# Choosing the rows of eight experts: one expert at a time, three bits a round, inside the expert passes

## The chip, the cores and the metric

The kernel runs on one core of a Trainium2 chip. The time is device microseconds of one execution, the median of several runs. A core has TensorE (PE, matmuls), VectorE (DVE), ScalarE (ACT), GpSimd (POOL) and SyncE (SP, which here issues DMA transfers); each has a queue of its own, executed in order, and the queues wait for each other by semaphores.

## The reference

A block of gated cross attention is followed by a gated mixture of experts. The second half is what matters here, for N = 8192 tokens of 256 values, E = 8 experts, two experts a token:

```
logits = xf @ router_w.T ; probs = softmax(logits) ; topw, topi = top_k(probs, 2)
topw = topw / (topw.sum(-1) + 1e-6)
capacity = int(1.25 * N / E)                      # 1280 tokens an expert
order = lexsort((-fw, fe))                        # per expert, heaviest first, ties by token
keep = rank < capacity                            # the others are dropped
eo = (silu(disp @ wg) * (disp @ wu)) @ wd         # 256 -> 1024 -> 256, per expert
out[token] += eo[slot] * weight
x = x + tanh(g_ffn) * out
```

Of each expert only the 1280 heaviest tokens are worked on; among equal weights the earlier token wins. The kernel needs the set of these tokens, in any order of slots.

## The kernel before

`attention` runs first and leaves `wsel` [128, 8, 64]: for each expert the weight of token t*128 + p, negative or zero where the token did not choose it. `experts` then has two stages.

**The choice.** `wsel` goes to DRAM and comes back as `wall`, so that 16 partitions hold the weights of one expert (lines 1162 and 1165). Thirty rounds, one bit each, build for all experts at once the largest threshold that at least 1280 weights reach: DVE counts (L1462, one instruction that compares 512 weights and adds up), PE adds over the 16 partitions (L1276), DVE sets the bit (L1480, L1485). Twelve rounds also hold a quarter of the low weights of expert 0 (L1474). Then DVE and PE find, for all experts, which weights lie above and which are equal to the threshold, and give every kept token a position (L1489 to L1527, with the matmuls of `ranks`). For one expert at a time the positions become a list of tokens: `slot_rhs` and eight `hot_group`s of 8 token tiles build one-hot matrices on DVE, `slot_sums` multiplies them on PE (64 matmuls), `slot_indices` makes the row numbers. The list of expert 0 is made before the passes, that of expert e+1 in the passes of expert e.

**The passes.** An expert has five passes (q = 0 to 4) of 256 slots. Weights and activations are each split into a high and a low 16-bit part, so a product is three matmuls. In a pass PE runs `up(0)`, `up(1)` (24 matmuls each), the transposes of the next pass (`slots_to_columns`), `down` of the pass before (48 matmuls), `up(2)`, `up(3)`; groups of `slot_sums` stand behind `down`, `up(2)` and `up(3)`. ACT computes `sg` (Silu) and the high halves. DVE computes for each m = 0 to 3 `hs` (L1619) and `hl` (`hidden_low`, L1596), once a pass `zl` (`tokens_low`, L1579), `y` (`weigh`, L1605), `wsc` (`slot_weights`, L1587), and in q = 0 to 2 a third of the next expert's low weights (`split_low`, L1454). POOL gathers rows two passes ahead and adds results to DRAM. SP loads the weights of the next expert. `down` of a pass needs that pass's last `hl`; `up(m)` needs `sg` and `hs` of two groups earlier, because `ps_g` and `ps_u` have two banks.

Of the kernel before, what the change touches and what calls it, by code (L numbers as in the profile page):

```python
# [19 lines left out]
P = 128  # L20
# [973 lines left out]
OH = 8  # L994
OHG = T // OH
OHC = 3
# [12 lines left out]
def experts(nc, dram, wsel, wts, ident, raw):  # L1009

    out_rows, rows = dram["out_rows"], dram["rows_flat"]
    BITS = range(29, -1, -1)

    with ExitStack() as es:
# [10 lines left out]
        wall = sb("wall", [P, N // HD])  # L1025
        junk = sb("junk", [P, N // HD], F16)
        cnt = sb("cnt", [P, 1], F16)
        cand = sb("cand", [P, 1], I32)
        low = [sb(f"low{n}", [P, 1], I32) for n in range(2)]
        inc = [sb(f"inc{n}", [P, 1], I32) for n in range(2)]  # L1030
        blk = sb("blk", [P, E, HD], F16)
        tri = sb("tri", [P, P], F16)
        ones = sb("ones", [P, P], F16)
        ones32 = sb("ones32", [P, P])
        tmask = sb("tmask", [T, T], F16)
        esel = sb("esel", [P, E])
        thr_k = sb("thr_k", [P, E])
        thr = sb("thr", [P, E])
        gt = sb("gt", [P, E, T], F16)
        eq = sb("eq", [P, E, T], F16)  # L1040
        kept = sb("kept", [P, E, T], F16)
        keq = sb("keq", [P, E, T], F16)
        inrank = sb("inrank", [P, E, T], F16)
        before = sb("before", [T, E, T], F16)
        ngt = sb("ngt", [P, E])
        need = sb("need", [P, E])
        pos_i = sb("pos_i", [P, E, T], I32)
        tile_i = sb("tile_i", [P, E, T], I32)
        pin = sb("pin", [P, E, T])
        jin = sb("jin", [P, E, T])  # L1050

        slot_p = sb("slot_p", [P, P], F16)
        slot_j = sb("slot_j", [P, SLOTS])
        tok_t = sb("tok_t", [P, T])
        part = sb("part", [P, 1])
        spare = sb("spare", [P, 1])
        pe_x = sb("pe_x", [P, T])
        je_x = sb("je_x", [P, T])
        hot = [sb(f"hot{n}", [P, OH, P], F16) for n in range(2)]
        hits = sb("hits", [P, T, SLOTS], F16)  # L1060
        rhs = [sb(f"rhs{n}", [P, T, 2 * SLOTS], F16) for n in range(2)]
        lst = sb("lst", [P, 2 * SLOTS])
# [32 lines left out]
        w_out = sem("w_out")  # L1095
        w_in = sem("w_in")
        counted = sem("counted")
        summed = sem("summed")
        stepped = sem("stepped")
        inc_set = sem("inc_set")  # L1100
        low_set = sem("low_set")
        keq_done = sem("keq_done")
        wl_quarter = sem("wl_quarter")
        thr_k_done = sem("thr_k_done")
        thr_mm = sem("thr_mm")
        thr_done = sem("thr_done")
        gt_done = sem("gt_done")
        eq_done = sem("eq_done")
# [3 lines left out]
        gtot_mm = sem("gtot_mm")  # L1112
        route = sem("route")
        rhs_step = sem("rhs_step")
        list_step = sem("list_step")
        rhs_done = sem("rhs_done")
# [22 lines left out]
        CONSTS = 19  # L1139
# [15 lines left out]

        block = es.enter_context(nc.Block())

        @block.sync
        def _(sp):

            wflat = dram["wflat"]
# [23 lines left out]
        def _(pool):  # L1185
            fl = dict(allow_small_or_imprecise_dtypes=True)
            sel = nc.gpsimd.affine_select
            nc.gpsimd.memset(blk[:], 1.0).then_inc(cp, 1)
            nc.gpsimd.memset(tri[:], 1.0).then_inc(cp, 1)
            nc.gpsimd.memset(ones[:], 1.0).then_inc(cp, 1)  # L1190
            nc.gpsimd.memset(ones32[:], 1.0).then_inc(cp, 1)
            nc.gpsimd.memset(tmask[:], 1.0).then_inc(cp, 1)
            nc.gpsimd.memset(esel[:], 0.0).then_inc(cp, 1)
            nc.gpsimd.memset(low[0][:], 0).then_inc(cp, 1)
            nc.gpsimd.memset(cand[:], 1 << BITS[0]).then_inc(cp, 1)
            pool.wait_ge(cp, 8)

            sel(out=blk[:], in_=blk[:], compare_op=ALU.is_ge, fill=0.0, base=0,
                pattern=[[-HD, E], [0, HD]], channel_multiplier=1).then_inc(cp, 1)
            pool.wait_ge(cp, 9)  # L1200
            sel(out=blk[:], in_=blk[:], compare_op=ALU.is_ge, fill=0.0, base=HD - 1,
                pattern=[[HD, E], [0, HD]], channel_multiplier=-1).then_inc(cp, 1)
            sel(out=esel[:], in_=esel[:], compare_op=ALU.not_equal, fill=1.0, base=0,
                pattern=[[-HD, E]], channel_multiplier=1).then_inc(cp, 1)
            nc.gpsimd.memset(zero[:], 0.0).then_inc(cp, 1)
# [3 lines left out]
            pool.wait_ge(cp, 13)  # L1209
            sel(out=tmask[:], in_=tmask[:], compare_op=ALU.is_ge, fill=0.0, base=-1,  # L1210
                pattern=[[1, T]], channel_multiplier=-1).then_inc(cp, 1)
            pool.wait_ge(cp, 14)
            nc.gpsimd.iota(slot_p[:], [[1, P]], base=0, channel_multiplier=0, **fl).then_inc(cp, 1)
            nc.gpsimd.iota(slot_j[:], [[1, SLOTS]], base=-int(KEPT), channel_multiplier=0, **fl).then_inc(cp, 1)
            nc.gpsimd.iota(tok_t[:], [[1, T]], base=1, channel_multiplier=0, **fl).then_inc(cp, 1)
            nc.gpsimd.iota(part[:], [[0, 1]], base=0, channel_multiplier=1, **fl).then_inc(cp, 1)
            nc.gpsimd.iota(spare[:], [[0, 1]], base=N + P, channel_multiplier=1, **fl).then_inc(cp, 1)
# [54 lines left out]
        def _(pe):  # L1272
            pe.wait_ge(cp, CONSTS)
            for k in range(len(BITS)):
                pe.wait_ge(counted, k + 1)
                nc.tensor.matmul(ps_i[:, 0:1], blk[:].rearrange("p e g -> p (e g)"), cnt[:],  # L1276
                                 start=True, stop=True).then_inc(summed, 1)

            pe.wait_ge(thr_k_done, 1)
            nc.tensor.matmul(ps_i[:, 0:E], ones32[:], thr_k[:], start=True, stop=True).then_inc(thr_mm, 1)  # L1280

            def ranks(mask, k):

                for e in range(E):
                    last = nc.tensor.matmul(ps_u[k][0:T, e:e + 1], mask[:, e, :], ones[:, 0:1], start=True, stop=True)
                last.then_inc(tot_mm, 1)
                pe.wait_ge(bef_done, k + 1)
                nc.tensor.matmul(ps_g[k][:], tri[:], mask[:].rearrange("p e t -> p (e t)"), start=True, stop=False)
                nc.tensor.matmul(ps_g[k][:], ones[0:T, :], before[:].rearrange("p e t -> p (e t)"),
                                 start=False, stop=True).then_inc(rank_mm, 1)  # L1290

            pe.wait_ge(gt_done, 1)
            nc.tensor.matmul(ps_y[0][:], ones[:], gt[:].rearrange("p e t -> p (e t)"), start=True,
                             stop=True).then_inc(gtot_mm, 1)
            pe.wait_ge(eq_done, 1)
            ranks(eq, 0)
            pe.wait_ge(route, 4)
            ranks(kept, 1)

            def slot_sums(e, ep, g, bank_free):  # L1300

                if g == 0:
                    pe.wait_ge(rhs_done, e + 1)
                    if bank_free:
                        pe.wait_ge(list_step, 3 * e - 2)
                pe.wait_ge(hot_done, OHG * e + g + 1)
                for k in range(OH):
                    t = g * OH + k
                    last = nc.tensor.matmul(ps_i[:, 0:2 * SLOTS], hot[g % 2][:, k, :], rhs[ep][:, t, :],  # L1309
                                            start=(t == 0), stop=(t == T - 1))  # L1310
                last.then_inc(hot_used, 1)
                if g == OHG - 1:
                    pe.wait_ge(hot_used, OHG * (e + 1))
                    pe.sem_inc(lst_mm, 1)

            for g in range(OHG):
                slot_sums(0, 0, g, False)
# [28 lines left out]
            def down(nn, par, ep):  # L1346

                pe.wait_ge(hl_done, PAIRS * (nn + 1))
                if due(nn - 1):
                    pe.wait_ge(y_done, nn - 1)  # L1350
                for c in range(CH):
                    terms = [(hx, w, f) for f in range(FC)
                             for hx, w in ((hh[par], wh[ep]), (hl[par], wh[ep]), (hh[par], wl[ep]))]
                    for k, (hx, w, f) in enumerate(terms):
                        a = 2 * GW + f * D
                        last = nc.tensor.matmul(ps_y[par][:, c * D:(c + 1) * D], hx[:, f, c * P:(c + 1) * P],  # L1356
                                                w[:, a:a + D], start=(k == 0), stop=(k == len(terms) - 1))
                last.then_inc(y_mm, 1)

            slots_to_columns(0, 0)  # L1360

            def next_slots(e, ep, g):

                if g < OHG and later(e):
                    slot_sums(e + 1, 1 - ep, g, True)
# [79 lines left out]
        def _(dve):  # L1445
# [13 lines left out]
            for k, bit in enumerate(BITS):  # L1459
                if k:  # L1460
                    dve.wait_ge(stepped, k)
# [238 lines left out]
```

## Time and profile before

| | us |
|---|---|
| median of 3 runs (1442.64 to 1447.84) | 1447.15 |
| the profiled execution, its own time | 1446.38 |
| its span, first to last instruction | 1444.6 |
| PE busy in the span | 1279.6 (89%) |
| DVE busy | 938.0 (65%) |
| ACT busy | 710.2 (49%) |
| POOL busy | 483.8 (33%) |

Durations are read from the profiled execution. Busy shares are averages over stages with different limits: what a change is worth is read from the stage it is in. The granted clock (PEclk) is TensorE's, as a share of 2.4 GHz; 0.50 is 1.2 GHz. A matmul's duration overlaps the next one's, so the cost of matmuls in a row is read from start to start. In the timeline "x8" merges eight instructions in a row.

### The profile page before, as it was taken

The page shows a single profiled execution, that of the slowest core. Times are in us where ns is not written, and L with a number is a line of the kernel's source. Part 1 is how long each engine was busy: PE and PEld are TensorE (multiplying, and loading weights), DVE is VectorE, ACT ScalarE, POOL GpSimd, SP SyncE. Part 2 cuts the span into 40 slices and gives each one's busy share as a digit, 9 for nine tenths or more (in the row PEclk, how much of TensorE's full clock was granted, in tenths as well). Part 3 has the DMA queues.
Part 4 walks back from the last instruction along what each step waited for, and adds up shares of the span by engine and source line. Part 5 has one row for each costly group of instructions (what it writes and reads, how often), then busy time and mean ns, then how long its engine had stood idle before and what let it go on. Part 6 is the DMA issues. An engine that isn't in the chain of part 4 may idle for free.

```text
span 1444.6 us, 34285 instructions
## 1 busy us (share of the span) xinstructions
PE 1279.6 (89%) x12501; PEld 965.9 (67%) x12501; DVE 938.0 (65%) x1605; ACT 710.2 (49%) x1162; POOL 483.8 (33%) x581
## 2 busy tenths in 40 slices
PE   3899999999999999962129999999999999999995
PEld 2455655555566656532017898888988888898884
DVE  1677877777877777626866666575756657574441
ACT  2477777777777777642004333243333334343331
POOL 5134344444444444221011334333333333233222
PEclk9999999999999999985558999999999999999998
DMA  3234554555545444344201324232332313312112
GB/s 109 75 102 137 139 141 137 139 130 141 140 138 141 140 141 127 104 141 100 88 10 51 92 41 114 37 89 60 64 91 60 98 30 89 64 31 42 31 24 22
DMA packets 157546, 131.77 MB, mean 91 GB/s; under 512 B 33792, under 2 KB 144256, under 8 KB 157440
## 3 DMA queue, kind: packets, MB, share of 16 engines
q1 hardware_dynamic: 140928, 108.20, 26.3%
q0 software_dynamic: 15360, 21.31, 9.0%
q8 instruction: 74, 1.21, 0.4%
q10 hardware_dynamic: 1152, 0.79, 0.2%
q14 instruction: 32, 0.26, 0.1%
HBM read 71.64 MB, written 28.97 MB: 70 GB/s over the span
## 4 chain that ended last, share of the span: by engine, by line
PE 46%; DVE 4%; DMA 1%; issue 1%; ACT 0%; POOL 0%; DVEq 0%; POOLq 0%; PEldq 0%
PE ps_g L1342 15%; PE ps_y L1356 15%; PE ps_u L1342 15%; DVE junk L1462 2%; PE ps_z L1326 1%; PE ps_i L1309 1%; DVE hot L1550 1%; DVE cand L1485 0%; DVE inc L1480 0%; DVE wl L1474 0%; DMA out_rows<-y,sidx 0%; PE ps_i L1276 0%; DMA wflat<-wsel 0%; DMA got<-rows,gidx 0%; DMA wall<-wflat 0%
## 5 line engine op out<-in xcount | busy, mean ns | idle before, releaser
L918 DVE TENSOR_REDUCE mx<-ps_s 128x4 f32<-128x1024 f32 x256 | 312.4, 1220 | 112.6 <-PE ps_s L554 112.4
L748 ACT ACTIVATE pT<-ps_k 128x1024 f32<-128x1024 f32 x256 | 260.3, 1017 | 76.7 <-PE ps_k L569 76.4
L1431 ACT ACTIVATE sg<-ps_g 128x512 f32<-128x512 f32 x160 | 95.6, 597 | 402.5 <-PE ps_u L1342 402.5
L1619 DVE SCALAR_TENSOR_TENSOR hs<-ps_u,sg 128x512 f32<-128x512 f32 x160 | 109.7, 689 | 261.2 <-ACT sg L1431 261.0
L1247 POOL DMA_INDIRECT out_rows<-y,sidx x80 | 134.5, 1681 | 420.5 <-DVE y L1605 253.6
L1342 PE MATMUL ps_g<-zh,wh 128*128 128x256 f16 x640 | 175.1, 274 | 4.7 <-issue 1.7
L1356 PE MATMUL ps_y<-wh,hh 128*128 128x256 f16 x640 | 175.3, 274 | 2.8 <-DVE hl L1596 2.8
L1356 PE MATMUL ps_y<-wl,hh 128*128 128x256 f16 x640 | 175.2, 274 | 0.0
L1356 PE MATMUL ps_y<-wh,hl 128*128 128x256 f16 x640 | 175.2, 274 | 0.0
L1342 PE MATMUL ps_g<-zh,wl 128*128 128x256 f16 x640 | 175.1, 274 | 0.0
L1342 PE MATMUL ps_g<-zl,wh 128*128 128x256 f16 x640 | 175.1, 274 | 0.0
L1342 PE MATMUL ps_u<-zh,wh 128*128 128x256 f16 x640 | 175.0, 274 | 0.0
L1342 PE MATMUL ps_u<-zh,wl 128*128 128x256 f16 x640 | 175.0, 274 | 0.0
L1342 PE MATMUL ps_u<-zl,wh 128*128 128x256 f16 x640 | 175.0, 274 | 0.0
L583 PE MATMUL ps_v<-pT,va 128*32 128x256 f32 x2048 | 138.8, 389 | 1.1 <-ACT pT L748 1.1
L1231 POOL DMA_INDIRECT got<-rows,gidx x80 | 90.3, 1129 | 115.3 <-DVE sidx L1567 75.0
L569 PE MATMUL ps_k<-qa,ka 49*128 49x256 f16 x1024 | 101.4, 277 | 11.7 <-ACT pT L748 9.4
L1596 DVE TENSOR_TENSOR hl<-hs,hh 128x512 f16<-128x512 f32 x160 | 109.6, 685 | 2.3
L554 PE MATMUL ps_s<-ka,qa 48*128 48x256 f16 x1024 | 100.4, 274 | 11.8 <-DVE mx L918 6.2
L1420 ACT CAST hh<-hs 128x512 f16<-128x512 f32 x160 | 98.1, 613 | 21.2 <-DVE hs L1619 21.1
L503 POOL TENSOR_TENSOR ve<-mv,eps_sb 128x2 f32<-128x2 f32 x32 | 6.2, 194 | 274.5 <-DVE mv L975 274.5
L569 PEld LDWEIGHTS ps_k<-qa,ka 49*128 49x128 f16 x1024 | 29.3, 94 | 88.7 <-issue 45.0
(189 smaller groups left out, 2524.3 us busy)
## 6 DMA issues: line engine op xcount, KB each, us to landing
xt<-in_x SPq DMA_DIRECT2D x32, 256.0 KB, 4.1
cT<-in_ctx SPq DMA_DIRECT2D x32, 256.0 KB, 2.9
qa<-qh SPq DMA_DIRECT2D x128, 64.0 KB
ka<-kh SPq DMA_DIRECT2D x128, 64.0 KB, 2.6
xr<-in_x SPq DMA_DIRECT2D x32, 256.0 KB, 2.8
rb<-rinv SPq DMA_DIRECT2D x32, 256.0 KB
out_rows<-x SPq DMA_DIRECT2D x32, 256.0 KB, 2.3
rows<-zr SPq DMA_DIRECT2D x32, 256.0 KB, 2.5
```

Source lines behind the costliest of these rows:

```text
L554: last = nc.tensor.matmul(ps_s[:, a * 512 + c * S:a * 512 + (c + 1) * S], qa[rB][lo:lo + KROWS, t, c * P:(c + 1) * P], ka[rB][lo:lo + KROW ...
L569: last = nc.tensor.matmul(ps_k[:, a * 512 + c * S:a * 512 + (c + 1) * S], ka[rC][lo:lo + KROWS + 1, t, c * P:(c + 1) * P], qa[rC][lo:lo + ...
L583: last = nc.tensor.matmul(ps_v[g // 2][32 * j:32 * j + 32, (g % 2) * S:(g % 2 + 1) * S], va[:, rr, g % 2, c, value_slot(s), :], pT[:, (s / ...
L748: nc.scalar.activation(pT[:, t % NPT, :, :, :].rearrange("p a c q -> p (a c q)"), ps_k[:], ACT.Exp, scale=SM_SCALE / M_SCALE).then_inc(p_d ...
L918: nc.vector.tensor_reduce(mx[:, t // 4, :, :, t % 4].rearrange("p c a -> p a c"), ps_s[:].rearrange("p (a c k) -> p a c k", a=KC, c=TC), A ...
L1247: nc.gpsimd.indirect_dma_start(out=out_rows, out_offset=bass.IndirectOffsetOnAxis(ap=sidx[ep][:, t:t + 1], axis=0), in_=y[par][:, c, :], i ...
L1342: last = nc.tensor.matmul(bank[:, h * CS:(h + 1) * CS], w[:, a:a + P], zz[:, c, :], start=(k == 0), stop=(k == len(terms) - 1))
L1356: last = nc.tensor.matmul(ps_y[par][:, c * D:(c + 1) * D], hx[:, f, c * P:(c + 1) * P], w[:, a:a + D], start=(k == 0), stop=(k == len(term ...
L1420: nc.scalar.copy(hh[par][:, 2 * m:2 * m + 2, :], hs[m % 2][:]).then_inc(hh_done, 1)
L1431: nc.scalar.activation(sg[m % 2][:], ps_g[m % 2][:].rearrange("p (c q) -> p c q", c=2), ACT.Silu, scale=1.0 / (Z_SCALE * W_SCALE)).then_in ...
L1596: nc.vector.tensor_tensor(hl[par][:, 2 * m:2 * m + 2, :], hs[m % 2][:], hh[par][:, 2 * m:2 * m + 2, :], ALU.subtract).then_inc(hl_done, 1)
L1619: nc.vector.scalar_tensor_tensor(out=hs[m % 2][:], in0=ps_u[m % 2][:].rearrange("p (c q) -> p c q", c=2), scalar=H_SCALE / (Z_SCALE * W_SC ...
```

## The change

The tokens of an expert are chosen from its own 64 columns of `wsel`, without a relayout. A round tests seven thresholds at once: DVE compares 7x64 weights (`mask`), reduces them to seven counts, PE adds the counts over all partitions by a matmul with ones, and DVE takes the largest threshold that 1280 weights reach and makes the next seven candidates. Ten rounds of three bits replace thirty of one. The ranks, positions and lists are computed for this expert alone. Slots are addressed as 64 x 20 instead of 128 x 10, four groups of 16 token tiles replace eight of 8, and `pe_x`, `je_x`, `slot_j` and the token numbers are 16-bit.

Expert 0 is chosen before the passes, and so are the first four rounds of expert 1. All other choices are cut into turns, 18 an expert (0 to 9 rounds, 10 thresholds, 11 ranks, 12 positions and one-hot inputs, 13 to 16 `hot` groups, 17 indices). The passes hold up to four turns each: turns 0 to 3 of expert e+2 in q = 4 of expert e, turns 4 to 17 of expert e+1 in q = 0 to 3. On DVE turn 0 of a pass stands behind hs(0), turn 1 behind hl(0), turn 2 behind `zl`, turn 3 behind hl(1) and ahead of `weigh`. PE's part of the four turns stands between the halves of `down`, behind `down`, behind `up(2)`, and behind `up(0)` of the next pass. The twelve quarters of the low weights of expert 0 go into eight rounds of expert 0 and four of expert 1. `weigh` and `split_low` keep their engine.

```diff
-OH = 8
+LO = 64
+HI = CAP // LO
+OH = 16
 OHG = T // OH
-OHC = 3
+RADIX = 8
+ROUNDS = 10
+BITS = 3
+PICKS = RADIX - 1
+LEAD = 4
+TURNS = 4
...
-            sp.dma_start(wflat.rearrange("(e p t) -> p e t", e=E, p=P), wsel[:]).then_inc(w_out, 16)
-            sp.wait_ge(w_out, 16)
-            sp.dma_start(wall[:], wflat.rearrange("(q n) -> q n", q=P)).then_inc(w_in, 16)
...
+            def sums(e, k):
+
+                pe.wait_ge(counted, ROUNDS * e + k + 1)
+                nc.tensor.matmul(ps_i[:, SUMS], ones[:], cnt[:], start=True, stop=True).then_inc(summed, 1)
...
+            def help_select(e, n):
+
+                if n < ROUNDS:
+                    sums(e, n)
+                elif n == ROUNDS:
+                    totals(e)
+                elif n == ROUNDS + 1:
+                    ranks(e)
+                elif ROUNDS + 3 <= n < ROUNDS + 3 + OHG:
+                    slot_sums(e, n - ROUNDS - 3)
...
                     up(nn, par, ep, 0)
+                    if q and later(e):
+                        help_select(e + 1, turn_of(q - 1, TURNS - 1))
+                    elif not q and due(e) and later(e):
+                        help_select(e + 1, turn_of(CHUNKS - 1, TURNS - 1))
                     up(nn, par, ep, 1)
                     if q < CHUNKS - 1 or later(e):
                         slots_to_columns(nn + 1, 1 - par)
                     if due(nn):
-                        down(nn - 1, 1 - par, ep if q else 1 - ep)
-                    next_slots(e, ep, OHC * q)
+                        down(nn - 1, 1 - par, ep if q else 1 - ep, lambda: help_now(0))
+                    else:
+                        help_now(0)
+                    help_now(1)
                     up(nn, par, ep, 2)
-                    next_slots(e, ep, OHC * q + 1)
+                    help_now(2)
                     up(nn, par, ep, 3)
-                    next_slots(e, ep, OHC * q + 2)
...
+                nc.vector.tensor_tensor(mask[:], w_e[:].unsqueeze(1).to_broadcast([P, PICKS, T]),
+                                        picks(k).bitcast(F32).unsqueeze(2).to_broadcast([P, PICKS, T]),
+                                        ALU.is_ge).then_inc(masked, 1)
+                dve.wait_ge(masked, ROUNDS * e + k + 1)
...
+                    nc.vector.tensor_reduce(cnt[:], mask[:], AX_X, ALU.add).then_inc(counted, 1)
+
+            def refine(e, k):
+
+                now, nxt = best[k % 2], best[(k + 1) % 2]
+                dve.wait_ge(summed, ROUNDS * e + k + 1)
+                nc.vector.scalar_tensor_tensor(out=now[:, 1:], in0=ps_i[:, SUMS], scalar=float(CAP),
+                                               in1=picks(k).bitcast(F32), op0=ALU.is_ge, op1=ALU.mult).then_inc(picked, 1)
+                dve.wait_ge(picked, ROUNDS * e + k + 1)
+                nc.vector.tensor_reduce(nxt[:, 0:1], now[:, 0 if k else 1:], AX_X, ALU.max).then_inc(low_set, 1)
+                if k + 1 < ROUNDS:
+                    dve.wait_ge(low_set, ROUNDS * e + k + 1)
+                    nc.vector.scalar_tensor_tensor(out=cand[:], in0=steps[:], scalar=BITS * (ROUNDS - 2 - k),
+                                                   in1=nxt[:, 0:1].bitcast(I32).to_broadcast([P, PICKS]),
+                                                   op0=ALU.logical_shift_left, op1=ALU.bitwise_or).then_inc(cand_set, 1)
...
+            for n in range(ROUNDS + 4 + OHG):
+                if n == ROUNDS + 1:
+                    dve.wait_ge(cp, CONSTS)
+                select(0, 0, n)
+                if 2 <= n < ROUNDS:
+                    low_quarter(n - 2)
...
+            for n in range(LEAD):
+                select(1, 1, n)
+                low_quarter(ROUNDS - 2 + n)
...
-                        if m == 0 and q == 0 and later(e):
-                            slot_rhs(e + 1, 1 - ep)
-                        if m < OHC and OHC * q + m < OHG and later(e):
-                            hot_group(e + 1, OHC * q + m)
+                        if m == 0:
+                            select_now(0)
                         if m:
                             hidden_low(nn, par, m - 1)
+                        if m == 1:
+                            select_now(1)
+                        if m == 2:
+                            select_now(3)
                         if m == 1 and (q < CHUNKS - 1 or later(e)):
                             tokens_low(nn + 1, 1 - par)
+                        if m == 1:
+                            select_now(2)
                         if m == 2 and due(nn):
                             weigh(nn - 1, 1 - par)
```

`select(e, ep, n)` on DVE is turn n: `refine` of the round before and `count` (comparison and reduction) for n below 10, then `above`, `tiles_before`, `places` and `slot_rhs` together, four `hot_group`s, and `slot_indices`.

## Rows read from the trace of the kernel before

**Rows 1.** Busy time by stage: us, each engine's busy us, granted clock, DMA, GB/s.
```profile
0.00:675.00 675.00, 601.80 (x6016) 363.46 (x6016) 479.12 (x783) 463.92 (x776) 255.89 (x402) 0.97 0.47 129
675.00:760.50 85.50, 14.42 (x121) 8.21 (x121) 61.46 (x197) 6.94 (x6) 7.14 (x23) 0.50 0.18 52
760.50:1444.60 684.10, 663.41 (x6364) 594.24 (x6364) 397.40 (x626) 239.31 (x381) 220.73 (x156) 0.99 0.28 59
```

**Rows 2.** Timeline, end of attention to first count: start us, us, instruction [idle before].
```profile
674.55 0.24 DVE L886 SCALAR_TENSOR_TENSOR wsel<-hit,wts 128x48 f32<-128x48 f32 x1
...
675.29 0.21 POOL L1188 MEMSET blk<- 128x128 f16 x1 [9.59 <-POOLq L127]
...
680.89 0.75 DVE L1462 TENSOR_SCALAR_CACHE_REDUCE junk<-wall,cand 128x512 f16<-128x512 f32 x1 [1.51 <-DMA wall<-wflat]
```

**Rows 3.** Timeline, DVE in a round with a quarter and one without.
```profile
683.29 0.68 DVE L1474 SCALAR_TENSOR_TENSOR wl<-raw,wh 128x512 f16<-128x512 f32 x1
...
683.89 0.15 DVE L1480 TENSOR_SCALAR inc<-ps_i 128x1 int32<-128x1 f32 x1
...
714.32 0.09 DVE L1462 DVE_READ_ACCUMULATOR junk<-wall,cand 128x1 f16 x1
...
714.69 0.16 DVE L1480 TENSOR_SCALAR inc<-ps_i 128x1 int32<-128x1 f32 x1 [0.21 <-PE ps_i L1276]
714.88 0.16 DVE L1485 SCALAR_TENSOR_TENSOR cand<-inc,low 128x1 int32<-128x1 int32 x1
```

**Rows 4.** Timeline, from the last round to the first expert matmul.
```profile
727.92 0.23 DVE L1489 TENSOR_SCALAR thr_k<-esel,cand 128x8 f32<-128x8 f32 x1
...
739.72 0.20 DVE L1535 COPY pe_x<-pin 128x64 f32<-128x64 f32 x1
...
752.46 0.16 DVE L1567 SCALAR_TENSOR_TENSOR sidx<-tok,unused 128x10 int32<-128x10 f32 x1
...
757.99 1.12 PE L1326 MATMUL ps_z<-ident,got 128*128 128x128 f32 x4 [6.31 <-DMA got<-rows,gidx]
...
760.52 0.39 PE L1342 MATMUL ps_g<-zh,wh 128*128 128x256 f16 x1 [1.42 <-DVE zl L1579]
```

**Rows 5.** Groups by line and form: count, busy us, mean ns, idle before.
```profile
L849 DVE TENSOR_TENSOR oh<-tied,pick 128x464 f32<-128x464 f32 x1 | 0.6, 641 | 0.0
L847 DVE TENSOR_REDUCE pick<-tied 128x58 f32<-128x464 f32 x1 | 0.6, 636 | 0.0
L849 DVE TENSOR_TENSOR oh<-tied,pick 128x48 f32<-128x48 f32 x1 | 0.2, 208 | 0.0
L1550 DVE TENSOR_TENSOR hot<-slot_p,pe_x 128x1024 f16<-128x1024 f16 x64 | 77.3, 1217 | 0.0
L1514 DVE TENSOR_TENSOR keq<-inrank,eq 128x512 f16<-128x512 f16 x1 | 0.4, 426 | 0.0
L1276 PE MATMUL ps_i<-cnt,blk 128*128 128x1 f16 x30 | 5.6, 186 | 51.3 <-DVE junk L1462 51.3
```

**Rows 6.** Timeline within the passes of an expert, PE, ACT and DVE.
```profile
941.69 0.35 PE L1309 MATMUL ps_i<-rhs,hot 128*128 128x20 f16 x8
...
941.89 0.60 ACT L1431 ACTIVATE sg<-ps_g 128x512 f32<-128x512 f32 x1
941.90 0.27 PE L1342 MATMUL ps_g<-zh,wh 128*128 128x256 f16 x1
...
943.86 0.68 DVE L1596 TENSOR_TENSOR hl<-hs,hh 128x512 f16<-128x512 f32 x1
...
944.46 2.28 DVE L1454 SCALAR_TENSOR_TENSOR wl<-raw,wh 128x2048 f16<-128x2048 f32 x1
...
946.66 0.68 DVE L1596 TENSOR_TENSOR hl<-hs,hh 128x512 f16<-128x512 f32 x1
...
947.13 0.60 PE L1326 MATMUL ps_z<-ident,got 128*128 128x128 f32 x4
...
947.57 0.27 PE L1356 MATMUL ps_y<-wh,hh 128*128 128x256 f16 x1
947.68 0.27 PE L1356 MATMUL ps_y<-wh,hl 128*128 128x256 f16 x1
```

More of the change, by code:

```diff
@@ L1022, in sem @@
             return es.enter_context(nc.semaphore(name))
[L1025 to L1031, printed above, removed]
+        w_e = sb("w_e", [P, T])
+        mask = sb("mask", [P, PICKS, T], F16)
+        cnt = sb("cnt", [P, PICKS], F16)
@@ L1054, in experts @@
-        tok_t = sb("tok_t", [P, T])
-        part = sb("part", [P, 1])
-        spare = sb("spare", [P, 1])
[L1057 to L1062, printed above, removed]
+        tmask = sb("tmask", [P, P], F16)
+        both = sb("both", [P, 2 * T], F16)
+        n_gt = sb("n_gt", [P, 1], F16)
@@ L1063, in experts @@
+        je_x = sb("je_x", [P, T], F16)
+        hot = [sb(f"hot{n}", [P, OH, LO], F16) for n in range(2)]
+        hits = sb("hits", [P, T, HI], F16)
+        rhs = sb("rhs", [P, T, HI], F16)
+        base = sb("base", [LO, OHG * HI])
+        lst = sb("lst", [LO, OHG * HI])
         tok = sb("tok", [P, SLOTS])
@@ L1192, in _ @@
             nc.gpsimd.memset(tmask[:], 1.0).then_inc(cp, 1)
[L1193 to L1202, printed above, removed]
@@ L1272, in _ @@
         def _(pe):
[L1273 to L1300, printed above, removed]
+            pe.wait_ge(cp, C_ONES)
+            def sums(e, k):
+                pe.wait_ge(counted, ROUNDS * e + k + 1)
+                nc.tensor.matmul(ps_i[:, SUMS], ones[:], cnt[:], start=True, stop=True).then_inc(summed, 1)
@@ new lines, in totals, with ranks @@
+            def totals(e):
+                pe.wait_ge(both_done, 2 * e + 2)
+                nc.tensor.matmul(ps_i[:, TOT], both[:], ones[:, 0:1], start=True, stop=True)
+                nc.tensor.matmul(ps_i[:, GT], ones[:], n_gt[:], start=True, stop=True).then_inc(tot_mm, 1)
+            def ranks(e):
+                pe.wait_ge(bef_done, 2 * e + 2)
+                nc.tensor.matmul(ps_i[:, P:2 * P], tri[:], both[:], start=True, stop=False)
+                nc.tensor.matmul(ps_i[:, P:2 * P], ones[:], before[:], start=False, stop=True).then_inc(rank_mm, 1)
@@ L1316, in _ @@
+            for k in range(ROUNDS):
+                sums(0, k)
+            pe.wait_ge(cp, CONSTS)
+            totals(0)
+            ranks(0)
             for g in range(OHG):
-                slot_sums(0, 0, g, False)
+                slot_sums(0, g)
             def slots_to_columns(nn, par):
@@ L1357, in down @@
                                                 w[:, a:a + D], start=(k == 0), stop=(k == len(terms) - 1))
+                    if c == 0 and between is not None:
+                        between()
                 last.then_inc(y_mm, 1)
+            for k in range(LEAD - 1):
+                sums(1, k)
             slots_to_columns(0, 0)
-            def next_slots(e, ep, g):
-                if g < OHG and later(e):
-                    slot_sums(e + 1, 1 - ep, g, True)
+            sums(1, LEAD - 1)
             def pair(j):
```

332 lines of the change are left out of this document (166 added, 166 removed).

## The prediction

> **What bounds the kernel now.** I cut the span by stage first [rows 1]. Between 675 us, where attention ends, and 760.5 us TensorE is busy 14.4 of 85.5 us, VectorE 61.5: a serial stretch that chooses rows. After 760.5 us TensorE is busy 663 of 684 us at full clock and bounds the kernel; VectorE is busy 397 us there, so it has room on the average, not necessarily in every stretch. The timeline then splits the serial stretch. The relayout of the weights through DRAM costs 6.1 us, from the end of the last `wsel` write to the first count (674.79 to 680.89 [rows 2]). The 30 rounds of one bit take 47.0 us (680.89 to 727.9), the rest of the choice for all experts 11.8 us (727.9 to 739.7), the lists of expert 0 12.9 us (739.7 to 752.6), and gather, transposes and splits 7.9 us, up to the first matmul of an expert at 760.52 [rows 4].
>
> So each microsecond taken out of the first stretch counts in full; each microsecond by which TensorE waits in the second is added in full.
>
> **The first stretch after the change.** The weights stay in `wsel`. Counting waits only for one iota on POOL, whose first instruction runs at 675.29 [rows 2]; with it (0.2 us, like the 0.21 of that memset), `first` and a copy of 64 columns (some 0.2 each), counting begins at about 675.9: 5.0 us earlier.
>
> One round is a comparison of 7x64 = 448 elements, a reduction of the same, a matmul and three small operations. The nearest rows are 464 elements: 0.64 us for each of the two, as 641 and 636 ns [rows 5]. Scaled to 448 and with 0.03 us between dependent operations they take 0.65 and 0.62 us, 1.27 together. From the end of a count to the operation that reads the sum goes 0.28 us (714.41 to 714.69), and a small dependent operation takes 0.19 (714.69 to 714.88) [rows 3], three 0.57. A round is thus 1.27 + 0.28 + 0.57 = 2.12 us. Eight rounds also carry a quarter of the low weights, which holds the next operation back 0.60 instead of 0.28 us (683.29 to 683.89 [rows 3]): 2.45 us. Ten rounds, the last without new candidates: 2 x 2.12 + 8 x 2.45 - 0.19 = 23.65 us against 47.0.
>
> Ranking one expert instead of eight: two comparisons with a sum (0.6), two small matmuls (0.4), two operations (0.45), two 128-column matmuls at the low clock (0.45), and seven dependent operations of 64 columns at 0.2 (1.4; 48 columns took 208 ns [rows 5]): 3.3 against 11.8 us.
>
> The lists: `hits` and `rhs` are now 64x20 = 1280 elements each, four `hot` groups have 1024. An operation with a broadcast input took 1217 ns for 1024 [rows 5], that is 1.48 for 1280. All inputs are 16-bit now. A 16-bit operation without broadcast took 426 ns for 512 elements [rows 5], half the time per element; so 0.82 and 0.69 us are the lower bounds of `hits` and `hot`. I take the broadcast row, since it is broadcasting that these share. Then 2.95 (hits, rhs) + 4 x 1.14 + 0.7 (last 16 matmuls) + 1.45 (seven small operations) = 9.7 against 12.9 us; at the lower bounds 6.5.
>
 By this rule the operations keep 1217 ns, the forecast's side; by the 426 ns row alone the kernel would come out near 1415 us, the second rival below. No row here has a 16-bit operation with such an axis.
>
> Ahead of the first expert matmul stand now four rounds for expert 1, each with a quarter: from the index to the last 1.27 + 3 x 2.45 + 0.6, with 0.35 for the two operations before them 9.6 us; the gather and transposes (5.4 us, 752.6 to 757.99 [rows 4]) lie beside these, then the token split 0.7: 10.35 against 7.9 us.
>
> Sum of the stretch: 1.1 + 23.65 + 3.3 + 9.7 + 10.35 = 48.1 us against 85.7. **Gain 37.6 us**; at the 16-bit bounds 41.
>
> **What the expert stage gets in return.** Seven choices (experts 1 to 7) are now spread over its passes, and TensorE's queue holds their matmuls at fixed places: after `up(0)` (the fourth turn of the pass before), after each half of `down`, after `up(2)`. It waits there if VectorE is late.
>
> The work of a pass: a group of eight slot matmuls holds up TensorE 0.21 us (941.69 to 941.90), `up` is 24 matmuls of 0.109 us = 2.62 us, transposes 0.44 (947.13 to 947.57), `down` two halves of 2.62 [rows 6]; 16.1 us together, 16.3 with four sums. VectorE needs 0.60 us from one 512-element operation to the next (943.86 to 944.46), nine of them a pass, 0.90 for `weigh`, 0.18 for `wsc`, and 2.20 for a split of low weights (944.46 to 946.66) in the passes q = 0 to 2 [rows 6]: 6.5 or 8.7 us. A round adds 0.57 + 0.65 + 0.53 = 1.75, four a pass 7.0. So q = 0 needs 15.7 us of VectorE and cannot always be on time; I follow it by the queues, with time from the start of the pass.
>
> `sg` starts 0.20 us after the last matmul of its `up` (941.69 to 941.89 [rows 6]) and `hs` 0.63 after that. The first half of `down` ends at 8.34, its sum is there at 8.58, the next candidates are counted at 10.42; TensorE asks at 11.0. **In the loop of one turn 0.5 us are spare**, and 0.59 in the next. The late part comes behind `up(2)`: `hs(2)` can begin at 14.5, and then stand in VectorE's queue hs, hl, the fourth turn (1.75), weigh, wsc, hs, hl, split (2.20) and the last hl: 14.5 + 1.20 + 1.75 + 1.08 + 1.20 + 2.20 + 0.69 = 22.6. `down` of the next pass needs that hl at 16.3 + 5.7 = 22.05: **TensorE waits 0.6 us** at the start of `down` in q = 1. In q = 1 the turns are small from the third on, and VectorE catches up, to 4.9 us in the frame of q = 2. There turn 12 (places 1.35, hits and rhs 2.95) stands ahead of hs, hl and the first hot: 4.9 + 0.60 + 4.3 + 1.20 + 1.2 = 12.2. TensorE asks for that hot group behind `down`, at 11.1: **it waits 1.1 us**. In q = 3 and q = 4 VectorE (about 9 and 13.5 us of work) is on time; the indices are ready at some 10.6 us in q = 3, and the gather that needs them has until the transposes of the next pass. Waits: 1.8 us x 7 = 12.6 us.
>
> The new matmuls: 64 slot matmuls an expert as before (no change; their results are as wide, 20 columns), ten sums, two totals, two ranks. Per short matmul I take 0.05 us, between 0.026 (0.21 over 8 [rows 6]) and 0.186, the whole of a one-column matmul [rows 5]: 0.8 us an expert, 5.6 us for seven; the bounds are 2.5 and 18. **Cost of the stage 18 us.** POOL is passed over: it loses its wait for the relayout, and its scatters, some 2 us later with `weigh`, still leave the next gather several us.
>
> **Forecast.** The profiled execution took 1446.38 us (span 1444.6 and 1.8 around it), the median of the runs is 1447.15. 1446.4 - 37.6 + 18.2 = **1427 us**. About 0.5% (7 us) is what this measurement tells from no change.
>
> **The rivals.** (1) *Short matmuls cost their whole latency*, 0.186 us: 14 x 7 x 0.186 = 18 instead of 5.6 us, 1440. For it: each has a wait of its own. Against it: the groups of eight in the same place cost 0.21 in all [rows 6]. (2) *The 16-bit operations run at half the time in spite of the broadcast*: the first stretch gains 41, the wait of 1.1 us in q = 2 goes, 0.6 stays: 1446.4 - 41 + 4.2 + 5.6 = 1415. For it the 426 ns row, against it the unknown of the inner axis. (3) *The loop of a round becomes TensorE's bound*, the one that ends slower. Its place is between the two halves of `down` and `up(2)`; it costs nothing up to 0.5 us above my 2.13 us. Beyond, each 0.1 us costs 0.1 x 10 rounds x 7 = 7 us. With 13 us of waits and 5.6 of matmuls the gain is gone at 19 us more, that is when comparison and reduction take together some 0.8 us more than 1.27; at 1.0 us more the kernel takes 1427 + 35 = 1462. For it: the margins are small and the queues are in lockstep. Against it: two broadcast inputs and reductions already run at these rates [rows 5].
>
> **How the numbers follow.** Forecast 0.56 (1420 to 1435 us), rival 1 0.14, rival 2 0.20, rival 3 0.10 (of which 0.03 within 0.5%). Rival 1 lies just at the edge: 0.10 faster, 0.04 same. So faster 0.86, same 0.07, slower 0.07. The range reaches from 1410 (rival 2 and the cheap matmuls) to 1441 (rival 1), and leaves out about 0.1 at the upper end and 0.05 at the lower.
>
> **What would show it.** The first `up` starts near 723 us; ten rounds of 2.1 to 2.5 us; `hot` and `hits` at 1.2 and 1.5 us (0.69 and 0.82 for rival 2). In the expert stage VectorE's busy time grows by some 120 us to about 520. TensorE's idle time stands before the first slot matmul of q = 2 (about 1.1 us, 7 times) and before `down` of q = 1 (0.6). Idle time before the sums in every pass is rival 3; gaps after them, with nothing to wait for, rival 1. I am wrong if the first `up` is not before 735 us, or if TensorE's waits exceed 5 us an expert.

## The result, and the profile after

The changed kernel takes 1441.41 us (median of 20 runs, 1434.3 to 1447.56), the one before 1447.12 (20 runs, 1441.7 to 1451.71): ratio 0.9961, 95% interval 0.9945 to 0.9976. It is faster by 0.4%, which is less than the half per cent that the prediction took as the least it could tell from no change, though the interval leaves out 1. Forecast were 1427 us and a range of 1410 to 1441.

The profiled execution after has the same span as before, 1444.6 us (its own time 1446.32), although the median fell. The difference lies in attention, which the change does not touch: its last router matmul ended at 676.1 us in this profile and at 670.6 in that of before, and in the ten experiments below, with the same attention, between 665.7 and 672.7. So times are compared here by stage.

| | before | after | difference | forecast |
|---|---|---|---|---|
| last router matmul to first expert matmul | 89.9 | 52.7 | -37.2 | -37.6 |
| first expert matmul to the end ("the stage") | 684.1 | 715.8 | +31.8 | +18.2 |

The sum is -5.4, the medians differ by 5.7. The first stretch came as forecast; the stage of the passes gave back 14 us more. The busy times by stage answer to [rows 1]: us, then busy us of PE, PEld, DVE, ACT, POOL, granted clock, DMA share, GB/s.

```profile
0.00:676.10 676.10, 603.20 (x6016) 364.42 (x6016) 476.61 (x762) 464.37 (x774) 256.94 (x402) 0.96 0.47 128
676.10:728.76 52.66, 8.24 (x86) 6.09 (x86) 46.08 (x130) 8.10 (x9) 6.65 (x17) 0.50 0.21 56
728.76:1444.60 715.84, 680.48 (x6458) 600.94 (x6458) 498.08 (x1007) 236.68 (x380) 216.23 (x156) 0.98 0.27 58
```

VectorE works 101 us more in the last stage, as 397 became 498; TensorE's busy time grows by 17 us for 94 matmuls more; as durations overlap, what these cost is read from start to start, in the table below. The first stretch in the timeline, answering to [rows 2 to 4]: the first iota, one round without a quarter, the last index, the first expert matmul.

```profile
680.75 0.14 POOL L1189 IOTA steps<- 128x7 int32 x1 [9.61 <-POOLq L127]
...
683.80 0.63 DVE L1466 TENSOR_TENSOR mask<-w_e,cand 128x448 f16<-128x448 f32 x1
684.46 0.62 DVE L1471 TENSOR_REDUCE cnt<-mask 128x7 f16<-128x448 f16 x1
...
685.36 0.17 DVE L1477 SCALAR_TENSOR_TENSOR best<-ps_i,cand 128x7 f32<-128x7 f32 x1 [0.28 <-PE ps_i L1267]
...
685.96 0.62 DVE L1466 TENSOR_TENSOR mask<-w_e,cand 128x448 f16<-128x448 f32 x1
...
718.37 0.16 DVE L1561 SCALAR_TENSOR_TENSOR sidx<-tok,unused 128x10 int32<-128x10 f32 x1
...
728.76 0.39 PE L1334 MATMUL ps_g<-zh,wh 128*128 128x256 f16 x1 [1.25 <-DVE zl L1614]
```

A round takes 2.16 us (683.80 to 685.96; forecast 2.12). The groups by line and form answer to [rows 5]: count, busy us, mean ns.

```profile
L1471 DVE TENSOR_REDUCE cnt<-mask 128x7 f16<-128x448 f16 x80 | 49.8, 622 | 2.7
L1466 DVE TENSOR_TENSOR mask<-w_e,cand 128x448 f16<-128x448 f32 x72 | 45.1, 627 | 2.4
L1539 DVE TENSOR_TENSOR hot<-slot_p,pe_x 128x1024 f16<-128x1024 f16 x32 | 38.8, 1217 | 0.0
L1288 PE MATMUL ps_i<-rhs,hot 128*64 128x20 f16 x512 | 22.9, 182 | 13.3 <-DVE hot L1539 13.2
L1524 DVE TENSOR_TENSOR hits<-je_x,slot_j 128x1280 f16<-128x1280 f16 x8 | 11.9, 1484 | 0.0
```

`hot` and `hits` run at the full 1217 and 1484 ns in spite of 16-bit inputs, so the second rival did not come. The Trainium skill, VectorE: DVE Perf Modes, on what auto-detection checks, asks for step ±1 in every tensor for the two-fold 16-bit rate; here the trace agrees, with these two numbers.

What TensorE waited for in the stage, in us, times and longest:

```profile
PE ps_i L1288 <- DVE hot L1539: 7.5, 7, 1.2
PE ps_y L1348 <- DVE hl L1648: 6.5, 7, 2.8
PE ps_g L1334 <- issue: 4.8, 2, 2.4
PE ps_i L1267 <- DVE cnt L1471: 3.4, 1, 3.4
```

The first two were forecast: seven waits of 1.0 to 1.2 us for the first `hot` of q = 2, six of 0.5 to 0.7 for the last `hl` (the seventh, 2.79 us, is the very last `down`, and the kernel before has it too). The last two were not. The wait for the count is in the first pass of all: that pass has no `down`, so turns 0 and 1 meet on TensorE with nothing between them.

```profile
737.38 0.17 PE L1267 MATMUL ps_i<-cnt,ones 128*128 128x7 f16 x1
740.90 0.18 PE L1267 MATMUL ps_i<-cnt,ones 128*128 128x7 f16 x1 [3.36 <-DVE cnt L1471]
```

"issue" is TensorE waiting for nothing that the profile shows, at the point where the loop over pairs jumps back. Before it was one wait of 1.68 us; now there are two with five matmuls between them, and behind the second the matmuls are 0.21 us apart instead of 0.11, the lower clock level:

```profile
1077.55 0.28 PE L1334 MATMUL ps_g<-zh,wh 128*128 128x256 f16 x1 [2.43 <-issue]
...
1078.00 0.27 PE L1334 MATMUL ps_g<-zl,wh 128*128 128x256 f16 x1
1080.59 0.37 PE L1334 MATMUL ps_g<-zh,wl 128*128 128x256 f16 x1 [2.32 <-issue]
1080.76 0.42 PE L1334 MATMUL ps_g<-zh,wh 128*128 128x256 f16 x1
1080.97 0.42 PE L1334 MATMUL ps_g<-zl,wh 128*128 128x256 f16 x1
```

The trace also has the transfers that bring instructions, 16 KB each. Between 1071 and 1081 us their queue moved three (packets, MB, share of the 16 DMA engines):

```profile
q8 instruction: 3, 0.05, 2.2%
```

They began at 1072.8, 1073.8 and 1077.75 us, the third between the two waits, and the next at 1082.4; elsewhere in the stage one begins every 9 to 16 us. In the kernel before, two began 3.1 us apart at its jump.

If one adds up, over the stage, the distances from one matmul's start to the next by kind, with waits apart, the 31.8 us come out as follows.

| term | measured | forecast |
|---|---|---|
| waits for the first hot (7.5) and the last hl (3.7) | +11.2 | 12.6 |
| waits for hot and behind slot matmuls that before had (1.39, 1.16) | -2.5 | 0 |
| wait for the count in the first pass | +3.4 | 0 |
| waits for its own instructions (4.75 against 1.68) | +3.1 | 0 |
| sums 2.3, totals and ranks 1.2 | +3.5 | 5.6 |
| slot matmuls (16.9 against 12.9) | +4.0 | 0 |
| half clock, 3.2 us behind the first pass's wait, 5.5 behind the jump | +4.4 | 0 |
| the rest of up, down and transposes | +4.8 | 0 |

The half clock doubles the matmuls' time, so half of its duration counts. Of the last line some 2.1 us are the tails of matmuls: the last one before a wait counts more, up to 0.27 instead of 0.11 us. Another 2.0 us belong to the slot matmuls, though they stand at the matmul ahead of a group:

```profile
779.46 0.27 PE L1334 MATMUL ps_u<-zh,wl 128*128 128x256 f16 x1
779.66 0.67 PE L1288 MATMUL ps_i<-rhs,hot 128*64 128x20 f16 x16
780.27 0.28 PE L1334 MATMUL ps_g<-zh,wh 128*128 128x256 f16 x1
```

The matmul ahead takes 0.20 us from its start to the group's instead of 0.11, in all 21 groups that are not waited for (21 x 0.093 = 2.0); before it was 0.11. Some 0.7 us are not assigned.

### The profile page after: what moved, and what is told of

It reads as the page before. It is cut to its first block, busy times and chain, and to the rows that moved or that the text cites. A ratio compares the mean times of both kernels' runs of the same rounds, so it can differ in the third digit from the quotient of the medians.

```text
span 1444.6 us, 34790 instructions
## 1 busy us (share of the span) xinstructions
PE 1291.9 (89%) x12560; PEld 971.4 (67%) x12560; DVE 1020.8 (71%) x1898; ACT 709.1 (49%) x1162; POOL 479.8 (33%) x575
## 3 DMA queue, kind: packets, MB, share of 16 engines
q8 instruction: 76, 1.25, 0.4%
## 4 chain that ended last, share of the span: by engine, by line
PE 39%; DVE 9%; issue 3%; ACT 1%; DMA 0%; POOL 0%; DVEq 0%; ACTq 0%; POOLq 0%
PE ps_y L1348 12%; PE ps_g L1334 12%; PE ps_u L1334 12%; DVE hl L1648 1%; DVE hs L1668 1%; PE ps_i L1288 1%; DVE mask L1466 1%; ACT sg L1435 1%; DVE hits L1524 1%; DVE hot L1539 1%; PE ps_z L1318 1%; DVE cnt L1471 1%; DVE wl L1591 1%; DVE y L1641 0%; ACT wh L1404 0%
## 5 line engine op out<-in xcount | busy, mean ns | idle before, releaser
L1220 POOL DMA_INDIRECT got<-rows,gidx x80 | 84.7, 1059 | 107.4 <-DVE sidx L1561 58.5
```

## The experiments

Each is an edit of the changed kernel. "The stage" is again the time from the first expert matmul to the end, 715.8 us in the changed kernel; it is read from one profile of each. In the profile of the changed kernel matmuls ran at half clock for 17.7 us of the stage in sum, in that of the kernel before for 9.0; in the experiments this differs also in places that an edit does not touch (at the start of the stage 2.6 to 5.8 us), so a microsecond or two of each difference is chance.

**No choices in the passes.**

```diff
-                if n < ROUNDS:
+                if False:
                     sums(e, n)
-                elif n == ROUNDS:
-                    totals(e)
...
+                nc.vector.tensor_copy(gidx[ep][:], gidx[1 - ep][:])
+                nc.vector.tensor_copy(sidx[ep][:], sidx[1 - ep][:]).then_inc(idx_done, 1)
...
-                        if later(to - 1):
-                            select(to, ep if q == CHUNKS - 1 else 1 - ep, turn_of(q, x))
+                        if later(to - 1) and turn_of(q, x) == ROUNDS + 3 + OHG:
+                            same_rows(to, 1 - ep)
```

> Leaves out the choices of experts 1 to 7 inside the passes: experts 1 to 7 work on the row numbers of expert 0, copied; all else as in the changed kernel, the four rounds of expert 1 ahead of the passes too. It measures what the choices cost the stage of the passes, which runs 716.3 us in the changed kernel from the first expert matmul to the end and 684.1 in the one before. Theory A (choices cost TensorE by waits for VectorE, by their own matmuls and by clock falls behind the waits): without them the stage is 684.1 less the slot matmuls of before (12.9) and its waits for hot (2.5), so about 669 us, 47 less than now. Rival B (part of the growth has nothing to do with the choices, such as a longer fetch of instructions at the loop's jump back, 4.75 us here against 1.68, and the clock's fall behind it, 2.8): the stage stays near 677 us.

Measured: stage 667.7 us, 48.1 less; in all 1393.75 us. Theory A. The waits left are 2.04 us at the jump back, with no fall of the clock behind it, and the 2.79 of the last `down`. So the choices cost the stage 48 us now, and cost it 16.4 before (684.1 - 667.7).

**The first pass.**

```diff
-                    help_now(1)
+                    if due(nn):
+                        help_now(1)
                     up(nn, par, ep, 2)
-                    help_now(2)
+                    help_now(2 if due(nn) else 1)
                     up(nn, par, ep, 3)
+                    if not due(nn):
+                        help_now(2)
```

> In the very first pass only, TensorE's turns 1 and 2 stand behind up(2) and up(3) instead of directly behind turn 0 (there is no down between them in that pass). Theory A: the wait of 3.36 us at the first pass and the 3.2 us of half clock behind it (1.6 us) are the collision of turns 0 and 1; both go, the stage is 5.0 us shorter (711), and no row of half clock stands between 741 and 745. Rival B: the wait only moves behind up(2) (VectorE needs two turns one behind the other), 2 us or more stay and the clock falls all the same.

Measured: stage 710.6 us, 5.2 less. The wait is 0.40 instead of 3.36 us and no half clock follows: theory A, but not in full, as a wait of 0.14 us for the count ahead of it and one of 0.87 for `hl` at the next `down` are new. So 1.95 us of waits and 1.6 of half clock, 3.5 us, are gained at this place; the other 1.7 are mostly half clock elsewhere (10.9 us in sum instead of 17.7).

**128 weight columns for the slot matmuls.**

```diff
-        hot = [sb(f"hot{n}", [P, OH, LO], F16) for n in range(2)]
+        hot = [sb(f"hot{n}", [P, OH, P], F16) for n in range(2)]
...
+            for n in range(2):
+                nc.gpsimd.memset(hot[n][:, :, LO:], 0.0).then_inc(cp, 1)
...
-                    last = nc.tensor.matmul(ps_i[0:LO, a:a + HI], hot[g % 2][:, k, :], rhs[:, g * OH + k, :],
+                    last = nc.tensor.matmul(ps_i[:, a:a + HI], hot[g % 2][:, k, :], rhs[:, g * OH + k, :],
...
-                nc.vector.tensor_tensor(hot[g % 2][:], slot_p[:].unsqueeze(1).to_broadcast([P, OH, LO]),
+                nc.vector.tensor_tensor(hot[g % 2][:, :, 0:LO], slot_p[:].unsqueeze(1).to_broadcast([P, OH, LO]),
```

> The hot matrices get 128 columns, of which VectorE writes the same 64 as now and the others are zero; the slot matmuls give 128 rows. Start to start a slot matmul takes 38 ns with 64 weight columns (0.61 for 16) and took 26 ns with 128 (0.205 for 8). Theory A (a weight load of fewer than 128 columns is slower): back to 26 ns, 0.41 us a group, 28 groups x 0.2 = 5.6 us less in the stage. The Trainium skill, TensorE: Matmul & The Clock Gate, section on the weight-path modes, says that the fast weight load is taken when the number of weights is 128. Rival B (the twice larger groups or the changed address of the results cost it): 0.61 stays, the stage does not change by more than 1 us.

Measured: stage 706.1 us, 9.7 less. The slot matmuls of the stage take 11.4 instead of 16.9 us, 25 ns each: theory A, with its 5.5 us. In the groups by form (columns as above) they stand as

```profile
L1290 PE MATMUL ps_i<-rhs,hot 128*128 128x20 f16 x448 | 15.5, 171 | 7.4 <-DVE hot L1541 7.4
```

where the mean duration hardly differs from 179 ns with 64 columns: the gain shows only from start to start. The rule that the expectation cites (the Trainium skill, TensorE: Matmul & The Clock Gate, weight-path modes: the fast load wants 128 weights) agrees with these runs, 25 against 38 ns. Nor does the matmul ahead of a group lose time any more:

```profile
769.57 0.27 PE L1336 MATMUL ps_u<-zh,wl 128*128 128x256 f16 x1
769.68 0.55 PE L1290 MATMUL ps_i<-rhs,hot 128*128 128x20 f16 x16
770.08 0.27 PE L1336 MATMUL ps_g<-zh,wh 128*128 128x256 f16 x1
```

That is 2.0 of the 4.2 us beyond theory A. Some 1.5 are half clock (14.8 us in sum instead of 17.7: less at the start of the stage, more behind the first pass's wait), 0.8 shorter waits at the jump and in the first pass. The edit changes the rows of the result with the weight columns; which of the two costs the time is not told apart.

**The pairs written out.**

```diff
-            pair(0)
-            with eng.Fori(1, E // 2 - 1) as j:
-                pair(j)
-            pair(E // 2 - 1)
+            for j in range(E // 2):
+                pair(j)
```

> The four pairs of experts are written out instead of pair 0, a loop of two and pair 3. Theory A (the 4.75 us that TensorE waited for its own instructions at 1077 to 1080 us, and the 5.5 us of half clock behind, come from the jump back): both go, the stage is 7.5 us shorter, 709. Rival B (straight code is fetched no faster): waits without a releaser appear somewhere else in the stage, of 4 us or more in sum.

Measured: stage 704.25 us, 11.6 less. TensorE's waits in the stage are now

```profile
PE ps_i L1286 <- DVE hot L1537: 7.1, 7, 1.0
PE ps_y L1346 <- DVE hl L1646: 5.7, 7, 2.8
PE ps_i L1265 <- DVE cnt L1469: 4.3, 2, 3.0
```

(1.25 of the 4.3 lie ahead of the first expert matmul). No wait without a releaser is left and no half clock in the middle of the stage: theory A, with more than its 7.5 us. Of the 4.1 beyond, 1.3 are shorter waits and some 2.4 half clock in other places (7.3 us in sum instead of 17.7). The Trainium skill, Runtime: NRT & Kernel Launch, section on instruction fetch mechanics, says that a taken branch to a page that isn't loaded has to wait for its fetch by DMA; the trace agrees, with the three transfers of instructions around the 4.75 us in the changed kernel, the two around the 1.68 us in the kernel before, and here none closer than 9 us to the next. Why the changed kernel stops twice at its jump, and the one without choices once, is not shown.

**Slot groups one turn later.**

```diff
-                elif ROUNDS + 3 <= n < ROUNDS + 3 + OHG:
-                    slot_sums(e, n - ROUNDS - 3)
+                elif ROUNDS + 4 <= n < ROUNDS + 4 + OHG:
+                    slot_sums(e, n - ROUNDS - 4)
...
-                elif n == ROUNDS + 3 + OHG:
+                elif n == ROUNDS + 4 + OHG:
                     slot_indices(e, ep)
```

> TensorE multiplies each slot group one turn later than VectorE makes its hot matrix (turns 14 to 17 instead of 13 to 16), and the indices follow at turn 18 instead of 17. Theory A (the wait of 1.07 us, 7 times, 7.5 us in sum, is VectorE's chain of positions, hits, rhs, hs, hl ahead of the first hot, of which TensorE asks too early): the wait goes, the stage is 7.5 us shorter than 715.8, about 708. Rival B: it moves to the second group or to the gather of the next expert's rows, which gets its row numbers some 2.5 us later; then a wait before the transposes of q = 4 or q = 0 appears, and less than 4 us are gained.

Measured: stage 703.6 us, 12.2 less; no wait for `hot` is left, none moved to the gathers. Theory A. Beyond the 7.5 us the matmuls of `down` take 2.1 us less and those of `up` 2.5: the tails before the waits, and again less half clock (9.2 us in sum instead of 17.7, worth 4.2).

**The last hl ahead of the split.**

```diff
+                        if m == PAIRS - 1:
+                            hidden_low(nn, par, m)
                         if m == 3 and q < PREP and later(e):
                             split_low(e + 1, 1 - ep, q)
-                        if m == PAIRS - 1:
-                            hidden_low(nn, par, m)
```

> On VectorE the last hl of a pass stands ahead of the split of low weights (2.20 us) instead of behind it. Theory A (the wait of 0.5 to 0.7 us ahead of down in q = 1, six times, 3.7 us, is this split in the queue): it goes, the last hl is there some 2.2 us earlier; the wait of the very last down (2.79 us, which the kernel before has too) stays; stage 712. Rival B: the split is then late for the hs of the next pass, and TensorE waits for that one in up(2) instead.

Measured: stage 715.6 us, nothing gained. The waits for `hl` are gone but for the last, those for the count and for `hot` have grown:

```profile
PE ps_i L1267 <- DVE cnt L1471: 13.2, 16, 3.3
PE ps_i L1288 <- DVE hot L1539: 8.6, 7, 1.4
...
PE ps_y L1348 <- DVE hl L1648: 2.8, 1, 2.8
```

Within the stage 4.1 us more for the count and 1.1 for `hot`, against 3.7 less. Neither theory as put: the split is late for what follows it, but what waits is the count, not `hs`. The lateness moved along the queue.

**Two more reductions in each round of the passes.**

```diff
+                    if not isinstance(e, int) or e > 1 or k >= LEAD:
+                        if not (isinstance(e, int) and e == 0):
+                            for n in range(2):
+                                nc.vector.tensor_reduce(spent[n][:], mask[:], AX_X, ALU.add)
                     nc.vector.tensor_reduce(cnt[:], mask[:], AX_X, ALU.add).then_inc(counted, 1)
```

> Each round inside the passes has two further reductions of 448 elements into an unused tile, 0.53 us each, ahead of the one that counts; so a turn's loop takes about 3.2 us instead of 2.13, the rounds ahead of the passes are as now. It tests the slack of 0.5 us. Theory A (slack 0.5 us in the loop between two halves of down and up(2), five such loops an expert; and the fourth turn lengthens VectorE's queue ahead of the last hl): 5 x 0.55 for the sums and 1.07 ahead of down, 3.8 us an expert, 26 us for seven, stage about 742, with waits of TensorE for the count of about 0.5 us some 35 times. Rival B (lockstep: every round costs its whole prolongation): 10 x 1.07 x 7 = 75 us, stage 790. Rival C (VectorE has more slack than worked out): below 5 us.

Measured: stage 753.0 us, 37.1 more. TensorE waits for the count 40 times instead of once, 32.9 us instead of 3.4, 0.76 us a time more. Between theories A and B, and much nearer A: 26 forecast, 37 measured, 75 under lockstep. These waits are 29.5 of the 37.1 us. A slack exists, as 1.07 us more cost 0.56 us a round over the 66 rounds inside the passes; that it is just 0.5 us in every loop is not shown.

**The scaling of results on ScalarE.**

```diff
-                    last = nc.vector.tensor_scalar(y[par][:, c, :], ps_y[par][:, c * D:(c + 1) * D], wsc[par][:, c, :],
-                                                   None, ALU.mult)
...
+                    last = nc.scalar.activation(y[par][:, c, :], ps_y[par][:, c * D:(c + 1) * D], ACT.Copy,
+                                                scale=wsc[par][:, c, :])
...
+                        if m == 2 and due(nn):
+                            weigh(nn - 1, 1 - par)
```

> The scaling of results (weigh, 0.90 us of VectorE a pass) runs on ScalarE, behind hh(1); all else as in the changed kernel. After the run with the last hl ahead of the split, in which the waits only changed their place (waits for hl 3.7 us less, for the count 4.1 more), theory A is that VectorE is full in q = 0 and q = 2, so that only taking work off it helps: the 0.90 us go from its queue ahead of the last hl and ahead of the first hot; the wait for hl (0.5 to 0.7 us, six times) goes, that for the first hot falls from 1.07 to 0.2 us; stage about 706. Rival B (order, not amount): the waits stay within 2 us of what they are, or ScalarE's later sg becomes a new wait; stage above 713.

Measured: stage 720.3 us, 4.5 more: rival B. The waits for `hl` went, but each wait for the first `hot` is 1.6 to 1.7 us instead of 1.0 to 1.2, and behind four of the seven the clock was low for 3.2 us. The timeline of q = 1 shows why (ScalarE, then VectorE):

```profile
751.35 0.84 ACT L1426 ACTIVATE y<-ps_y,wsc 128x256 f32<-128x256 f32 x2
752.07 1.92 ACT L1404 ACTIVATE wh<-raw 128x2048 f16<-128x2048 f32 x1
753.87 0.60 ACT L1446 ACTIVATE sg<-ps_g 128x512 f32<-128x512 f32 x1
...
754.51 0.69 DVE L1672 SCALAR_TENSOR_TENSOR hs<-ps_u,sg 128x512 f32<-128x512 f32 x1 [1.84 <-ACT sg L1446]
```

The scaling and the high split stand ahead of the fourth `sg`, `hs` waits 1.84 us for it, and split, `hl`, positions and `hot` follow behind. Work taken off the fuller engine was put in front of what it waits for.

**Four edits together**, and **the same with the scaling on ScalarE.**

> Four edits together: slot matmuls with 128 weight columns, slot groups multiplied one turn later, turns 1 and 2 of the first pass behind up(2) and up(3), pairs written out. Each alone gave 9.7, 12.2, 5.2 and 11.6 us of the stage; part of each was the phase of TensorE's clock, and these parts do not add. Theory A (the waits and matmuls add, 5.5 + 7.5 + 3.0 + 4.8 = 20.8, and the half clock in the middle of the stage goes, 4.4): stage about 688 (684 to 692), time 27 us below the changed kernel, about 1414, ratio to the kernel before 0.977. Rival B (a wait taken away lets the next one show): stage above 697, ratio above 0.983.

> The same four edits and the scaling of results on ScalarE. Theory A (the waits for hl in q = 1, 3.7 us, are what is left of VectorE's late work): 3.7 us less than without it, stage about 684, ratio 0.974. Rival B: no difference that can be measured from the run without it, as ScalarE's scaling delays sg or POOL's scatters.

Measured, medians of six runs each against eleven of the kernel before: 1409.26 us, ratio 0.9735 (interval 0.9712 to 0.9759), stage 687.4; and 1409.76 us, ratio 0.9745 (0.9720 to 0.9769), stage 682.6. Both beat both kernels. The first came as theory A had it (688). What theory A names, 20.8 us of waits and matmuls and 4.4 of half clock, makes 25.2 of the 28.4 us; the 2.0 at the matmuls ahead of the slot groups and some 1.3 of tails, which it did not count, make up most of the rest. The four gains of the single runs, 38.7 us in sum, do not add, as each holds half clock of the one profile that it is compared with. Of the second no difference in time can be told from the first. Its one profile has a stage 4.8 us shorter: the waits for `hl` in q = 1 are gone, 3.0 us, and the clock was low for less time. With slot groups a turn later there is no wait for `hot` that a late `sg` could lengthen.

## Why the prediction was wrong, step by step

- *The first stretch gains 37.6 us*: right, 37.2. The ten rounds took 23.7 us from the first comparison, forecast 23.65, the ranking 2.9 (3.3), the lists 10.3 (9.7), from the last index to the first matmul 10.2 (10.35).
- *Broadcast operations keep their rate*: right, 1217 and 1484 ns.
- *TensorE waits 1.1 us for the first hot and 0.6 for the last hl*: right in place and size, 1.07 and 0.62 on average (the two add up to 1.7, not 1.8, and the second occurs six times, so 12.6 us was a little high against 11.2). But "1.8 us x 7" left out the first pass. It was followed by the queues of a pass that has a `down`; the first has none, and there the same lockstep costs 3.4 us and 1.6 of half clock. This step failed by 5.0 us. The run with only that pass changed gave back 3.5 us at this place, and 0.9 moved to the next `down`.
- *"64 slot matmuls an expert as before (no change; their results are as wide, 20 columns)"*: wrong, and of the steps that failed the one that cost most. I looked at the moving side; the stationary side had gone from 128 to 64 columns, 26 to 38 ns a matmul, 4.0 us, and 2.0 us more at the matmuls ahead of the groups. With 128 columns it is 25 ns, and the 2.0 us go too.
- *0.05 us per short matmul*: 0.037, so 3.5 us instead of 5.6. The first rival's time (1440) is the one nearest to the result, but by luck: its mechanism, 18 us for the short matmuls, did not come.
- Not in the sum at all: the jump back of the loop, 3.1 us more and 2.8 of half clock. The row of before had shown 1.68 us; I had not asked what it was. Written out, it goes.
- *VectorE's lateness has a place*: half right. It has one where TensorE asks, but putting one operation ahead of another only moved it, and taking 0.9 us off VectorE made it worse as long as ScalarE was then late.

So the first stretch and the waits that were forecast came out, and the forecast failed at what the stage pays, 18 against 32 us, by three terms that were put at nothing: the slot matmuls (4.0 and 2.0 us), the jump back (5.9) and the first pass (5.0). Tails and what is not assigned make another 2.8, less 2.1 for the cheaper short ones, 1.4 for the forecast waits and 2.5 for waits that before had.

## What to carry to other kernels

When work is threaded through a pipeline in fixed places, follow the irregular passes too (the first without its predecessor, the one behind a loop's jump), not only the steady one: a wait there can cost more than itself, as behind the 3.36 us here, where the clock was low for another 3.2. When a matmul's shape changes, compare both its sides and read its cost from start to start, with the matmul ahead of it and the one behind. An operation moved to a less busy engine still has to be checked for what it then stands in front of.

## What the runs showed of the hardware that was not expected

- Groups of 20-column matmuls take 38 ns a matmul with 64 weight columns and 25 to 26 with 128, though the recorded duration hardly differs (179 and 171 ns). Within a group of the first kind the starts are 32 ns apart; the last is 110 ns ahead of the next matmul, and the one ahead of the group 0.20 us ahead of it instead of 0.11.
- The granted clock fell to its lower level behind four of seven waits of 1.6 to 1.7 us, behind none of the seven waits of 1.0 to 1.2 us, and behind the one of 3.36 us; behind the jump it did after two waits of 2.4 and 2.3 us with five matmuls between them, and not after single ones of 2.04 (without choices) and 1.68 us (kernel before). Length alone does not tell the four from the three: one of 1.71 us was followed by a fall, one of 1.72 was not.
- At one backward jump of its program TensorE waited 1.7 to 4.8 us, with two or three transfers of instructions, 16 KB each, within 5 us; with the loop written out there was no such wait.
